# Graph attention layer on one core: eight slots of gathered rows, three items gathered raw

**Profiler page.** How to read it: one execution, slowest core, us unless ns; L and a number is a source line. 1 busy time by engine, 2 the same in 40 slices (tenths; PEclk the granted TensorE clock), 3 DMA queues, 4 the chain that set the end, 5 groups by cost and what they waited for, 6 DMA issues and landing times.

```text
span 2068.8 us, 64602 instructions
## 1 busy us (share of the span) xinstructions
PE 1903.8 (92%) x20476; PEld 1819.7 (88%) x20476; DVE 1899.2 (92%) x5740; ACT 1545.0 (75%) x3811; POOL 1498.1 (72%) x1578
## 2 busy tenths in 40 slices
PE   7689999999999999999999999999999999999996
PEld 6589999889999988998989989988898899899986
DVE  8789999999999999999999999999999999999995
ACT  4467777777777777777777777777777777777774
POOL 4477777777777777777777777777777777777770
PEclk9899999999999999999999999999999999999997
DMA  7544443333333333344444443444444443333330
GB/s 224 157 123 121 121 120 119 121 121 122 122 121 119 118 116 117 120 121 121 121 122 122 121 122 120 121 121 121 121 121 121 121 122 121 119 115 118 118 116 15
DMA packets 155978, 250.66 MB, mean 121 GB/s; under 512 B 51696, under 2 KB 116336, under 8 KB 155936
## 3 DMA queue, kind: packets, MB, share of 16 engines
q1 hardware_dynamic: 105920, 147.62, 23.3%
q0 software_dynamic: 50016, 102.53, 17.0%
HBM read 236.18 MB, written 13.83 MB: 121 GB/s over the span
## 4 chain that ended last, share of the span: by engine, by line
POOL 64%; issue 23%; DVE 6%; PE 4%; DMA 1%; ACT 1%; SPq 1%; POOLq 0%; DVEq 0%; ACTq 0%
POOL gx L471 64%; PE pag L574 1%; DVE lg L927 1%; PE pz L551 1%; DVE pst L888 1%; DVE zl L921 1%; DMA xl_tab<-pf 1%; DVE pf L865 1%; PE pz L560 1%; DVE pz L908 0%; PE pz L553 0%; DVE zl L914 0%; ACT mt L727 0%; DVE pmv L877 0%; PE pch L619 0%
## 5 line engine op out<-in xcount | busy, mean ns | idle before, releaser
L471 POOL DMA_INDIRECT gx<-xl_tab,edg x1549 | 1477.1, 954 | 498.4 <-issue 471.7
L551 PE MATMUL pz<-w_e,ea 128*128 128x128 f32 x3126 | 558.2, 284 | 28.8 <-DMA gx<-xl_tab,edg 25.0
L551 PEld LDWEIGHTS pz<-w_e,ea 128*128 128x128 f32 x3126 | 441.9, 193 | 47.2 <-issue 45.4
L758 ACT ACTIVATE m<-m 128x1792 f32<-128x1792 bf16 x112 | 399.8, 3570 | 0.0
L703 ACT ACTIVATE zr<-pz 128x512 f32<-128x512 f32 (+1 forms) x447 | 241.1, 539 | 195.8 <-DVE pz L908 112.8
L574 PE MATMUL pag<-msg,m 128*128 128x136 f32 x3126 | 385.3, 282 | 0.7 <-DVE msg L1088 0.7
L574 PEld LDWEIGHTS pag<-msg,m 128*128 128x128 f32 x3126 | 373.5, 192 | 1.0 <-DVE msg L1088 1.0
L553 PE MATMUL pz<-gx,ident 128*128 128x128 f32 x1792 | 347.9, 276 | 0.0
L560 PE MATMUL pz<-xrw,mt 128*128 128x128 bf16 x4689 | 336.4, 220 | 0.0
L914 DVE SCALAR_TENSOR_TENSOR zl<-pz,zr 128x512 f32<-128x512 f32 (+1 forms) x447 | 274.6, 614 | 58.1 <-ACT zr L703 58.1
L560 PEld LDWEIGHTS pz<-xrw,mt 128*128 128x128 bf16 x4689 | 301.8, 98 | 5.5 <-ACT mt L727 0.2
(11 more groups left out here) (160 smaller groups left out, 3006.5 us busy)
## 6 DMA issues: line engine op xcount, KB each, us to landing
ea<-ea_t_in SPq DMA_DIRECT2D x112, 896.0 KB
gx<-xl_tab,edg POOLq DMA_INDIRECT x1549
xq<-x_in SPq DMA_DIRECT2D x112, 64.0 KB
xw<-x_in SPq DMA_DIRECT2D x112, 64.0 KB
out_rows<-ob SPq DMA_DIRECT2D x112, 64.0 KB
px<-x_in SPq DMA_DIRECT2D x33, 192.0 KB, 3.7
xl_tab<-pf SPq DMA_DIRECT2D x33, 192.0 KB, 3.2
drow<-dst_row_in SPq DMA_DIRECT2D x112, 56.0 KB
```

The source lines that it names most:

```text
L471: pool.indirect_dma_start(out=gx[:, j, c, :], out_offset=None, in_=rows, in_offset=bass.IndirectOffsetOnAxis(ap=edg[:, j, 0, c:c + 1], axi ...
L551: pe.matmul(pz[:, q % 2, k], ea[:, (j - 1) % 2, (c0 + k) * P:(c0 + k + 1) * P], w_e[:], start=k == 0, stop=False)
L758: nc.scalar.activation(m32[:, (j - 1) % UN], m16[:, (j - 1) % UN].rearrange("p n c -> p c n")[:, 0:CH], ACT.Copy).then_inc(a_m32, 1)
```

**Starting point.**

| | before |
|---|---|
| device time, median of 3 (lowest to highest) | 2069.72 us (2067.39 to 2071.23) |
| the profiled execution: its own time, its span | 2070.83 us, 2068.8 us |
| PE busy | 1903.8 us (92%) |
| DVE busy | 1899.2 us (92%) |
| ACT busy | 1545.0 us (75%) |
| POOL busy | 1498.1 us (72%) |
| chain that ended last | POOL 64%, issue 23%, DVE 6%, PE 4% |
| the gathers, POOL `gx<-xl_tab,edg` | 1549, mean 954 ns, idle before them 498.4 us, 471.7 of it "issue" |
| read and written | 250.66 MB, mean 121 GB/s |

**Computes.**

```python
h = _layer_norm(x, ln1_w)
xl = (h @ lin_l_w.T + lin_l_b).reshape(n, h_heads, c)
xr = (h @ lin_r_w.T + lin_r_b).reshape(n, h_heads, c)
e = (edge_attr @ lin_edge_w.T).reshape(-1, h_heads, c)
z = jax.nn.leaky_relu(xl[src] + xr[dst] + e, NEG_SLOPE)
logits = jnp.einsum('ehc,hc->eh', z, att)
m = jax.ops.segment_max(logits, dst, num_segments=n)
num = jnp.exp(logits - m[dst])
den = jax.ops.segment_sum(num, dst, num_segments=n)
msg = xl[src] * (num / den[dst])[..., None]
attn_out = jax.ops.segment_sum(msg, dst, num_segments=n).reshape(n, d) + attn_bias
x = x + attn_out
x = x + jax.nn.relu(_layer_norm(x, ln2_w) @ fc_w.T) @ proj_w.T
return _layernorm(x_in + x)
```

**Patch.** The gathered rows and the edge lists get eight slots; all other per-item buffers keep four, under the new name `SL`. The unrolling follows `UN`, so the loop bodies hold eight items and sixteen stand ahead of them. Three items gather raw rows, with fifteen raw batches instead of five. The edge list of item 0 is loaded among the first loads, and its gathers stand ahead of the wait for the table of items. The batch input `px` shares the memory of `m32`, the rows for `runf` (`drow`) get semaphores of their own, the loads on the SP queue are issued in another order, and several semaphores are merged into counted ones.

```diff
-UN = 4
+UN = 8
+SL = 4
-RAW = 1
+RAW = 3
-WT = 216
+WT = 224
...
-        px = sb("px", [P, PX, NB, D])
-        drow = sb("drow", [P, UN, P], I32)
+        drow = sb("drow", [P, SL, P], I32)
         gx = sb("gx", [P, UN, CH, D])
...
-        m32 = sb("m32", [P, UN, CH, P])
+        m32 = sb("m32", [P, SL, CH, P])
+        px = m32[:, 2:4].rearrange("p s c n -> p (s c n)")[:, 0:PX * NB * D].rearrange("p (b j d) -> p b j d", j=NB, d=D)
...
             sp.dma_start(bnd[:], bounds).then_inc(bounds_loaded, 16)
+            sp.dma_start(edg[:, 0], edges[:, 0:1].rearrange("p a k c -> p (a k) c")).then_inc(idx_loaded[0], 16)
             sp.dma_start(b_lr[:], blr.broadcast_to([P, 2 * D])).then_inc(bl_loaded, 16)
...
                     if b == 2 * PX:
                         sp.wait_ge(tables, 1)
-                        for w in range(RAW):
+                        for w in range(1, RAW):
                             load_edges(w, w)
...
+                if lo <= 6 < hi:
+                    s = j % 2
+                    if not (isinstance(w, int) and w < 8):
+                        sp.wait_ge(pe_xt, done(w, 8))
...
+                    sp.dma_start(xq[:, s], x[bass.ds(base, P), :]).then_inc(xq_loaded[s], 16)
...
+                    sp.dma_start(drow[0:CH * H, s, :], dst_row[bass.ds(g, 1)].rearrange("a c e -> (a c) e")).then_inc(drow_loaded[s], 16)
+                if lo <= 7 < hi:
...
+                    sp.dma_start(ea[:, s], ea_t[:, bass.ds(g, 1), :].rearrange("p a e -> p (a e)")).then_inc(ea_loaded[s], 16)
...
+                if lo <= 0 < hi and not (isinstance(w, int) and w < UN):
+                    sp.wait_ge(v_last, done(w, UN))
...
+                    load_edges(w, j)
...
-            n_items = items(sp, step, 7)
+            n_items = items(sp, step, 13)
...
             def gathers(w, j, r, groups=GROUPS):
-                pool.wait_ge(idx_loaded[j], in_slot(r, j, 0, UN, 32))
+                pool.wait_ge(idx_loaded[j], in_slot(r, j, 0, UN, 16))
...
+            gathers(0, 0, 0)
             pool.wait_ge(tables, 1)
             more = pool.value_load(more_i[0:1, 0:1], min_val=0, max_val=MAX_ROUNDS - G // UN)
             last_round = pool.snap(more + (G // UN - 1))
-            for w in range(PEEL):
+            for w in range(1, PEEL):
                 gathers(w, w % UN, w // UN)
```

More of the change, by code:

```diff
@@ L129, in gnn_kernel @@
         xrw = sb("xrw", [P, 2, 3, D], BF16)
-        xw = sb("xw", [P, UN, D])
+        xw = sb("xw", [P, SL, D])
         xq = sb("xq", [P, 2, D])
@@ L140, in gnn_kernel @@
         runf = sb("runf", [P, 2, P])
-        m16 = sb("m16", [P, UN, P, CW], BF16)
-        m32 = sb("m32", [P, UN, CH, P])
-        mt = sb("mt", [P, UN, CH * P], BF16)
+        m16 = sb("m16", [P, SL, P, CW], BF16)
+        m32 = sb("m32", [P, SL, CH, P])
+        px = m32[:, 2:4].rearrange("p s c n -> p (s c n)")[:, 0:PX * NB * D].rearrange("p (b j d) -> p b j d", j=NB, d=D)
+        mt = sb("mt", [P, SL, CH * P], BF16)
         zr = sb("zr", [P, CH, D])
@@ L148, in gnn_kernel @@
         vlast = sb("vlast", [P, CH, H])
-        vs = sb("vs", [P, UN, CH, 2 * H + 1], BF16)
+        vs = sb("vs", [P, SL, CH, 2 * H + 1], BF16)
         pen = sb("pen", [P, CH])
@@ L231, in gnn_kernel @@
         ea_loaded = sems("ea_loaded", 2)
-        xw_loaded = sems("xw_loaded", UN)
+        xw_loaded = sems("xw_loaded", SL)
+        drow_loaded = sems("drow_loaded", SL)
         xq_loaded = sems("xq_loaded", 2)
@@ L250, in gnn_kernel @@
         a_den = sem("a_den")
-        a_ln = sems("a_ln", 2); a_rs = sems("a_rs", 2); a_neg = sems("a_neg", 2); a_off = sems("a_off", 2)
-        a_dl = sem("a_dl"); a_apart = sem("a_apart"); a_sel = sem("a_sel"); a_hn = sem("a_hn"); a_out = sem("a_out")
+        a_norm_step = sems("a_norm_step", 2)
+        a_dl = sem("a_dl"); a_sel = sem("a_sel"); a_hn = sem("a_hn"); a_out = sem("a_out")
         v_last = sem("v_last"); v_diff = sem("v_diff"); v_m = sem("v_m")
@@ L387, in step @@
             def step(w, j, r, lo, hi):
-                if lo <= 0 < hi:
-                    if not (isinstance(w, int) and w < UN):
-                        sp.wait_ge(v_last, done(w, UN))
+                if lo <= 6 < hi:
+                    s = j % 2
+                    if not (isinstance(w, int) and w < 8):
+                        sp.wait_ge(pe_xt, done(w, 8))
                         alone(sp, sp_passed)
-                        sp.wait_ge(v_diff, done(w, UN))
+                        sp.wait_ge(v_xst, done(w, 8))
@@ L394, in step @@
                         alone(sp, sp_passed)
-                        sp.wait_ge(a_dl, done(w, UN))
-                        alone(sp, sp_passed)
-                        sp.wait_ge(pe_z, done(w, UN, 4, 4))
-                        alone(sp, sp_passed)
[L399 to L402, removed]
-                        alone(sp, sp_passed)
-                        sp.wait_ge(v_xst, done(w, 2))
-                        alone(sp, sp_passed)
@@ L406, in step @@
[L406 to L429, removed]
@@ L431, in _ @@
-            n_items = items(sp, step, 7)
+                    base = sp.value_load(item_i[0:1, 1, bass.ds(w - 6, 1)], min_val=0, max_val=N)
+                    sp.dma_start(xq[:, s], x[bass.ds(base, P), :]).then_inc(xq_loaded[s], 16)
+                    s = (j - 6) % SL
+                    if not (isinstance(w, int) and w < 6 + SL):
+                        sp.wait_ge(v_diff, done(w, 6 + SL))
+                        alone(sp, sp_passed)
+                    g = sp.value_load(item_i[0:1, 0, bass.ds(w - 6, 1)], min_val=0, max_val=G - 1)
@@ new lines, in step @@
+                    sp.dma_start(drow[0:CH * H, s, :], dst_row[bass.ds(g, 1)].rearrange("a c e -> (a c) e")).then_inc(drow_loaded[s], 16)
+                if lo <= 7 < hi:
+                    s = (j - 7) % 2
+                    if not (isinstance(w, int) and w < 9):
+                        sp.wait_ge(pe_z, done(w, 9, 4, 4))
+                        alone(sp, sp_passed)
+                    g = sp.value_load(item_i[0:1, 0, bass.ds(w - 7, 1)], min_val=0, max_val=G - 1)
+                    sp.dma_start(ea[:, s], ea_t[:, bass.ds(g, 1), :].rearrange("p a e -> p (a e)")).then_inc(ea_loaded[s], 16)
@@ new lines, in step @@
+                if lo <= 9 < hi:
+                    s = (j - 9) % SL
+                    if not (isinstance(w, int) and w < SL + 9):
+                        sp.wait_ge(v_y1, done(w, SL + 9))
+                        alone(sp, sp_passed)
+                    base = sp.value_load(item_i[0:1, 1, bass.ds(w - 9, 1)], min_val=0, max_val=N)
+                    sp.dma_start(xw[:, s], x[bass.ds(base, P), :]).then_inc(xw_loaded[s], 16)
+                if lo <= 0 < hi and not (isinstance(w, int) and w < UN):
+                    sp.wait_ge(v_last, done(w, UN))
+                    alone(sp, sp_passed)
+                    sp.wait_ge(a_dl, done(w, UN))
+                    alone(sp, sp_passed)
+                    sp.wait_ge(pe_z, done(w, UN, 4, 4))
+                    alone(sp, sp_passed)
+                    load_edges(w, j)
@@ new lines, in step @@
+                if lo <= 12 < hi:
+                    base = sp.value_load(item_i[0:1, 1, bass.ds(w - 12, 1)], min_val=0, max_val=N)
+                    sp.wait_ge(a_out, done(w, 12))
+                    alone(sp, sp_passed)
+                    if not (isinstance(w, int) and w == 12):
+                        sp.wait_ge(stored, (w - 12) * 16)
+                        alone(sp, sp_passed)
+                    sp.dma_start(out[bass.ds(base, P), :], ob[:, j % 2]).then_inc(stored, 16)
+            n_items = items(sp, step, 13)
@@ L567, in flip @@
                 for k in range(n):
-                    ins = pe.transpose(pmt[:, k * P:(k + 1) * P], m16[:, j, :, c0 + k], ident16[:])
+                    ins = pe.transpose(pmt[:, k * P:(k + 1) * P], m16[:, j % SL, :, c0 + k], ident16[:])
                 ins.then_inc(pe_mt, 1)
@@ L613, in step @@
                     pe.wait_ge(a_m32, done(w, 3))
-                    sums((j - 3) % UN, CH if b else LAST)
+                    sums((j - 3) % SL, CH if b else LAST)
                 if b:
@@ L618, in step @@
                     for k in range(CH):
-                        ins = pe.matmul(ch_cand[:, k], m16[:, (j - 2) % UN, :, k], vs[:, (j - 2) % UN, k],
+                        ins = pe.matmul(ch_cand[:, k], m16[:, (j - 2) % SL, :, k], vs[:, (j - 2) % SL, k],
                                         start=True, stop=True, skip_group_check=True)
@@ L634, in step @@
                         pe.wait_ge(v_acc, done(w, 3))
-                        pe.wait_ge(a_sel, done(w, 3))
+                        pe.wait_ge(a_sel, done(w, 3, 2, 2))
                     if p:
@@ L659, in step @@
                     for k in range(CH):
-                        ins = pe.matmul(ch_sh[:, k], mt[:, (j - 2) % UN, k * P:(k + 1) * P], ms[:],
+                        ins = pe.matmul(ch_sh[:, k], mt[:, (j - 2) % SL, k * P:(k + 1) * P], ms[:],
```

(65 more changed lines are left out.)

15 lines of the change are left out of this document (6 added, 9 removed).

**After the run.** New time over old: 1.0187, so slower.

| | before | after |
|---|---|---|
| device time, median | 2069.89 us (2067.39 to 2071.23, 4 runs) | 2108.10 us (2106.63 to 2109.99, 4 runs) |
| ratio after / before | | 1.0187, 95% interval 1.0169 to 1.0204 |
| span of the profiled execution | 2068.8 us | 2108.2 us |
| first message, last message (VectorE) | 120.0, 2048.2 us | 136.2, 2088.1 us |

The change makes the kernel 38 us slower. From the page of after: span, busy times, DMA queues, chain, and the gathers' group.

The account below looks back on a forecast made before the run. The prediction took GpSimd's row gathers to bound the kernel, with the other engines taking over after the change. A quicker pace worth 33 to 38 us, less 13 us of later start, gave 20 to 25 us: 2046 us, range 2036 to 2060 us.

Parts of the forecast that it names:

- GpSimd bounds the kernel before, at 17.45 us an item: GpSimd's row gathers: 321 in 400 us, fourteen to an item, were taken to bound the kernel at 17.45 us an item.
- Two items more ahead of the table end GpSimd's stream 34.9 us earlier: Start of GpSimd's stream: item 3 begins at about 73 us, so it ends 34.9 us earlier, by itself giving 2034.8 us.
- The consumers start 13 us later: Start of the consumers: ten more raw batches, 15.6 us on VectorE, less some 2 us covering the wait for first loads.
- Without waiting for gathers the consumers need 17.1 us an item, which gives back 33 to 38 us: About 109 full steps: 17.1 instead of 17.45 us an item gives 38 us, less 5 us of lead already used.
- The consumers hold 17.1 us throughout, in a loop of eight too: Loop of eight items: the consumers were assumed to keep 17.1 us an item, the pace seen from 120.0 to 342.2 us.
- its strongest way to the other side: Steady pace not set by gathers, or consumers not holding 17.1 us: only 13 us of raw batches remain, 2083 us; slower 0.04.
- More slots merely keep GpSimd from waiting, and merged semaphores move nothing: Slots for gathered rows only keep GpSimd from waiting with its new lead; merged semaphores were given no effect.

**Why the prediction was wrong.**

The prediction said 2046 us and faster; measured were 2108.1 us, 38 us slower than before. The main cause is the length of the loop bodies. The new slot count also sets the unrolling, so the loops hold eight items instead of four, and TensorE and ScalarE no longer keep such a body: they fetch their instructions again in each pass (88 instruction packets between 400 and 800 us, none before) and stand at the returns to its start, TensorE for 3.5 to 3.9 us and ScalarE for up to 5.2 us. That makes 11 steps of 22.3 us among steps of 17.1, 57 us in all. Loops of eight items alone, put into the kernel before, cost 53 us (2127.2 against 2073.9 us). The kernel after with no loop on TensorE and ScalarE took 2082.5 us, 25.6 us less, and was still 13 us slower than the kernel before beside it (2069.5 us): without the stops a second fault of the prediction shows, the pace of GpSimd, which is the next point.

Point by point:

- *GpSimd bounds the kernel before, at 17.45 us an item.* Right for the kernel before from about 380 us on. Wrong as a property of GpSimd: 17.45 us is its pace while the consumers wait for it. While it is ahead, a gather that starts within VectorE's bf16 comparison takes 1.61 instead of 0.94 us, and it needs 18.3 us an item (306 gathers in 400 us). Without any loop and with that comparison swapped for a float32 reduction of the same length, which leaves the one-hot matrices out, it made 319 in 400 us and the kernel took 2052.2 against 2069.5 us.
- *Two items more ahead of the table end GpSimd's stream 34.9 us earlier.* It did start item 3 at 75.35 us instead of item 1 at 73.01. But at 18.3 us an item the lead is used up near item 52 in the kernel without any loop, which therefore took 2083.3 us and not the 2108 - 57 = 2051 us that would be left with the stops gone. In the kernel as changed, the stops hide this: GpSimd is not on its chain.
- *The consumers start 13 us later.* Mechanism right, size low: the first message came 16.2 us later (136.2 against 120.0 us). The raw batches, counted as 15.6 us on VectorE less 2 us of waiting that they would cover, ended 17.7 us later (92.0 against 74.3 us). With three raw items and early gathers alone, in four slots, the kernel took 2092.8 against 2073.9 us.
- *Without waiting for gathers the consumers need 17.1 us an item, which gives back 33 to 38 us.* Right: 17.14 against 17.45 us on 109 steps, 33.8 us.
- *The consumers hold 17.1 us throughout, in a loop of eight too.* This is the step that failed: at each return to the loop's start a step took 22.3 us. It was taken from messages in the items ahead of the loop and in the first passes of a loop of four. The page before already showed only 20 and 22 packets on the instruction queues, a program that was loaded about once. The prediction did name a failure here as its strongest way to the other side, but priced it at no gain from the pace (2083 us) and not at a stop of its own for each return.
- *More slots merely keep GpSimd from waiting, and merged semaphores move nothing.* For the slots this holds only if the loops stay as they are: the same constant set the unrolling. The merged semaphores, the memory that `px` shares with `m32` and the new order of the loads had no run of their own; the later start, the long steps and the quicker pace add up to 39.5 of the 39.9 us by which the last message came later, and leave little for them.

The size of the bodies can be estimated from the traces. Written out in full, TensorE's 112 items took 165 instruction packets and 2.70 MB, 24 KB an item: 96 KB for a body of four, 193 KB for one of eight. The body of four was not fetched again (no instruction packet between 400 and 1900 us) and the body of eight was. The Trainium skill, "Runtime: NRT & Kernel Launch", section "Instruction fetch mechanics", states 128 KiB of instruction memory for TensorE and 32 KiB for most other engines, filled in blocks of 16 KiB, and that a taken branch to code outside the current window of two pages stalls for the fetch. For TensorE the traces agree, since 96 KB stayed and 193 KB did not, in packets of 16.4 KB. The same section also calls the memory two lines of 16 KiB; the body of 96 KB, fetched once, speaks against that for TensorE, and the measurement decides. The 57 us are from the steps of the trace, not from the page.

For the slower gathers, the Trainium skill, "SBUF — State Buffer", section "Who interferes with whom", states that a VectorE instruction with two inputs in SBUF contends with a GpSimd instruction that reads SBUF, since the second input comes over a read port that both share. The traces agree, if the gather counts as such an instruction (it reads its row numbers from `edg`, in SBUF): it takes 1.61 instead of 0.94 us when it starts 0.29 us into the comparison, 1.05 to 1.07 us when it starts with a float32 sum of two tensors in SBUF, and 0.94 us within the 2.01 us product that has one input in PSUM.

**What to carry to other kernels.**

- A constant that sets both the number of buffers and the unrolling changes the code's size with the buffers. Compare the packets on the instruction queues with those of a program loaded once, and with the bytes of a loop body, before doubling a body; here 20 packets became 192 and each return cost 5.2 us.
- The pace of an engine in the stretch where it is the bound is a pace in step with its consumers. What it does when it is ahead is to be read where it is ahead: between 200 and 340 us of the trace before 14 gathers took 14 x 1.316 = 18.4 us, not 17.45.
- Work that is moved ahead of a barrier to feed one engine delays the others that share the stage. Here it took 16 us from the consumers, and the 17 us that it could win showed only with the loops and the comparison out of the way as well (2052.2 against 2069.5 us). No run took the comparison out of the kernel before, so how much of the 17 us the early work alone gives stays open.

**What the runs showed of the hardware that was not expected.**

- A loop body of 96 KB on TensorE is kept from one pass to the next, one of 193 KB is fetched again in each pass. A return then costs TensorE a stop of 3.5 to 3.9 us in the kernel after and 5.3 to 6.1 us in the one with eight items and four slots. ScalarE stops for 4.0 to 5.6 us of its own at the same place: with TensorE's loop gone the steps at the returns still took 21.8 us, and 17.5 to 17.7 us with ScalarE's gone as well.
- Straight code of 2.70 MB on TensorE ran without such a stop, at 17.1 us an item.
- After a stop of 3.64 us TensorE ran its next matmuls at the lower clock level: 0.43 us from one pair to the next instead of 0.22, and a granted clock of 0.50 over the 3.4 us behind the stop.
- A gather that starts within a VectorE operation with both inputs in SBUF does not end before 0.81 us after that operation, whether it is the bf16 comparison (1.61 us) or a float32 sum (1.05 to 1.07 us). Within an operation that is as long as 2.01 us but has one input in PSUM it takes 0.94 us.
- While GpSimd was ahead, exactly 13 of its gathers fell on each item of VectorE (messages 17.12 us apart, a long gather at the same point of each). As the bound it made 14 in 17.5 us. The two engines fall into step with each other in both states.
